# A pre-norm attention and feed-forward block on one core: order of the low parts of the transposed x1 at both ends of the run

**Profile.** How to read it: one execution, slowest core, us unless ns; L and a number is a source line. 1 busy time by engine, 2 the same in 40 slices (tenths; PEclk the granted TensorE clock), 3 DMA queues, 4 the chain that set the end, 5 groups by cost and what they waited for, 6 DMA issues and landing times.

```text
span 402.5 us, 8336 instructions
## 1 busy us (share of the span) xinstructions
PE 389.7 (97%) x3019; PEld 355.5 (88%) x3019; DVE 337.8 (84%) x831; ACT 289.7 (72%) x640; POOL 308.7 (77%) x320
## 2 busy tenths in 40 slices
PE   8898989999999999999999999999999999999896
PEld 7576879999898989989898998989899998988885
DVE  4999978988888888888888898798889887787985
ACT  2787687795968779595977869597776969584340
POOL 2596478889797888889697888969788896945391
PEclk9999999999999999999999999999999999999999
DMA  7420020504114050502305050220505020202023
GB/s 271 143 103 2 7 99 1 211 2 156 55 54 157 2 210 1 181 30 85 126 1 211 2 209 2 103 107 2 209 2 210 0 106 3 105 2 91 15 85 125
DMA packets 6536, 35.07 MB, mean 87 GB/s; under 512 B 928, under 2 KB 1888, under 8 KB 2656
## 3 DMA queue, kind: packets, MB, share of 16 engines
q1 hardware_dynamic: 6144, 34.21, 22.6%
q10 hardware_dynamic: 352, 0.33, 0.3%
HBM read 17.76 MB, written 16.78 MB: 86 GB/s over the span
## 4 chain that ended last, share of the span: by engine, by line
PE 87%; DVE 7%; issue 2%; ACT 2%; DMA 1%; POOL 1%; DVEq 0%; ACTq 0%; SPq 0%
PE acc L1133 44%; PE acc L1122 19%; PE stage L1082 13%; PE logit L1175 4%; PE spread L1201 3%; PE logit L1082 2%; DVE ln_stats L734 2%; DMA x_tok<-in_L_attn_x_dram 1%; DVE x1t_lo L678 1%; DVE w_sq L794 1%; DVE u_ch L816 1%; DVE ln_stats L867 1%; DVE xt_lo L678 1%; PE acc L1082 1%; ACT xn L549 0%
## 5 line engine op out<-in xcount | busy, mean ns | idle before, releaser
L351 POOL TENSOR_TENSOR x<-x,z_scaled 128x512 f32<-128x512 f32 x60 | 77.7, 1308 | 14.1 <-ACT z_scaled L519 14.1
L338 POOL TENSOR_TENSOR u_lo<-u_ch,u_hi 128x1024 fp32r<-128x1024 f32 x29 | 70.0, 2413 | 7.5 <-ACT u_hi L500 7.4
L343 POOL TENSOR_TENSOR x_tok<-x_tok,bias 128x2048 f32<-128x2048 f32 x16 | 73.9, 4624 | 0.0
L482 ACT ACTIVATE x1t_hi<-stage 128x1024 fp32r<-128x1024 f32 (+1 forms) x32 | 32.5, 1016 | 35.9 <-PE stage L1082 35.9
L1133 PE MATMUL acc<-wf_hi,x1t_hi 128*128 128x256 f32 x256 | 54.4, 294 | 0.5 <-DVE x1t_lo L678 0.5
L1133 PE MATMUL acc<-wo_hi,u_hi 128*128 128x256 f32 x256 | 54.0, 292 | 0.5 <-ACT z_scaled L519 0.4
L858 DVE TENSOR_TENSOR x<-x_tok,acc 128x512 f32<-128x512 f32 x64 | 42.3, 678 | 14.4 <-PE acc L1133 14.2
L369 POOL TENSOR_TENSOR ln_rstd<-ln_var,neg_half 128x8 f32<-128x8 f32 (+1 forms) x33 | 51.9, 1574 | 2.6
L1133 PE MATMUL acc<-wf_hi,x1t_lo 128*128 128x256 f32 x256 | 51.6, 283 | 0.0
L1133 PE MATMUL acc<-wo_hi,u_lo 128*128 128x256 f32 x256 | 51.5, 283 | 0.0
L1133 PE MATMUL acc<-wo_lo,u_hi 128*128 128x256 f32 x256 | 51.4, 282 | 0.0
(11 more groups left out here) (117 smaller groups left out, 908.7 us busy)
## 6 DMA issues: line engine op xcount, KB each, us to landing
x_tok<-in_L_attn_x_dram SPq DMA_DIRECT2D x15, 1024.0 KB, 5.6
out_dram<-x SPq DMA_DIRECT2D x15, 1024.0 KB, 4.2
x_tok<-in_L_attn_x_dram SPq DMA_DIRECT2D x2, 512.0 KB, 5.9
out_dram<-x SPq DMA_DIRECT2D x4, 256.0 KB, 2.5
raw_q<-in_L_attn_W_qkv_dram ACTq DMA_DIRECT2D x1, 256.0 KB, 5.4
raw_f<-in_L_ffn_weight_dram SPq DMA_DIRECT2D x1, 256.0 KB, 5.2
raw_o<-in_L_attn_W_out_dram SPq DMA_DIRECT2D x1, 256.0 KB, 5.5
bias<-in_L_attn_b_out_dram SPq DMA_DIRECT2D x1, 128.0 KB
```

What stands on the lines that cost most here:

```text
L338: nc.gpsimd.tensor_tensor(u_lo[:, c], u_ch[:, c], u_hi[:, c].bitcast(F32), ALU.subtract).then_inc(u_lo_ready, 1)
L343: nc.gpsimd.tensor_tensor(x_tok[:, slot], x_tok[:, slot], bias[:].unsqueeze(1).to_broadcast([P, TILES, D]), ALU.add).then_inc(biased, 1)
L351: nc.gpsimd.tensor_tensor(x1[:, q, pair], x1[:, q, pair], z_scaled[:, pair], ALU.add).then_inc(out_ready, 1)
```

**Timings so far.**

| what | value |
|---|---|
| median of 3 runs | 404.36 us (404.27 to 404.42) |
| the profiled execution | 404.24 us |
| span of the profiled execution | 402.5 us |
| PE busy | 389.7 us (97%) |
| DVE busy | 337.8 us (84%) |
| ACT busy | 289.7 us (72%) |
| POOL busy | 308.7 us (77%) |
| granted PE clock, mean | 0.998 of full speed |

**Computes.**

```python
def block(x, W_qkv, temp, W_out, b_out, weight, disha):
    w = heads(layernorm(x) @ W_qkv.T)                       # (B, 16, N, 16)
    wn = w / max(norm_over_tokens(w), 1e-12)
    Pi = softmax(sum(wn * wn, axis=-1) * temp, axis=heads)
    dots = sum_over_tokens(Pi / (sum(Pi) + 1e-8) * w * w)
    u = -(w * Pi) / (1 + dots)
    x1 = x + u @ W_out.T + b_out
    xh = layernorm(x1)
    z = xh @ weight.T + sum_over_groups_of_64(xh) @ disha
    return x1 + z
```

**Change tried.** Six places change.

- In the first regular step (i = 2), DVE writes the first half of `x1t_lo` of batch 0 ahead of `attention_u` of batch 1, where it was behind it. ACT does the second `normalise` of batch 2 ahead of `exponents(1)`.
- Behind the steps, for the last batch but one (b - 1), DVE writes the first half of `x1t_lo` and the third `residual` ahead of `attention_u(b, q, 0)`; its last four `second_stats` go between the hops of the second attention half and behind the second half of `x1t_lo`.
- PE does `ffn(b - 1, 0)` ahead of `spread_pi(b, 1)` and `stage_x1(b - 1, 1)`, where it was behind both.
- The last batch is transposed in four pairs, alternating between `spread` and `stage`, where it was one half and two pairs; ACT and DVE split it pair by pair, and the `ffn` of each pair waits for its own pair of `x1t_lo`.
- The rstd of the last batch but one is computed on POOL in two halves, as that of the last batch was, with the `split_u` of the last batch between them.
- Its first two `z_scaled` wait for the first half alone.

```diff
--- before.py
+++ after.py
@@ -401,19 +401,21 @@
             def step(i, s):
 
                 sums = there(i - 2) and not last(i - 2)
-                if last(i - 2):
-
-                    q = s % 2
-                    pool.wait_ge(last_stats_half, 1)
-                    half_rstd(0, q, ln2_stats, ln2, last_chain, last_rstd_half, slice(0, HT))
-                    pool.wait_ge(stats2_ready, B)
-                    half_rstd(1, q, ln2_stats, ln2, last_chain, rstd2_ready, slice(HT, TILES))
+                if i - 2 >= B - 2:
+
+                    b, q, n = i - 2, s % 2, i - B
+                    pool.wait_ge(last_stats_half, n + 1)
+                    half_rstd(2 * n, q, ln2_stats, ln2, last_chain, last_rstd_half, slice(0, HT))
+                    if last(i - 1):
+                        split_u(i - 1, 0)
+                    pool.wait_ge(stats2_ready, b + 1)
+                    half_rstd(2 * n + 1, q, ln2_stats, ln2, last_chain, rstd2_ready, slice(HT, TILES))
                 elif there(i - 2):
 
                     b, q = i - 2, s % 2
                     reach(pool, stats2_ready, b + 1)
                     half_rstd(b, q, ln2_stats, ln2, ln2_chain, rstd2_ready)
-                if there(i - 1):
+                if there(i - 1) and not last(i - 1):
                     split_u(i - 1, 0)
                 if sums:
                     result(i - 2, s % 2, 0)
@@ -510,7 +512,12 @@
 
             def save_z(b, q, k):
 
-                if k == 0:
+                if b == B - 2:
+                    if k == 0:
+                        act.wait_ge(last_rstd_half, 1)
+                    elif k == PAIRS // 2:
+                        act.wait_ge(rstd2_ready, b + 1)
+                elif k == 0:
                     reach(act, rstd2_ready, b + 1)
                 reach(act, out_ready, PAIRS * b + k + 1)
                 reach(act, z_done, PAIRS * b + k + 1)
@@ -601,10 +608,10 @@
             u_high_part(0, 1, 0)
             save_rows(1)
             u_high_part(0, 1, 1)
+            normalise(2, 0, 2, 1)
             exponents(1)
             pi_high(1)
             staged_hi(xt_staged, 5, half(xt_hi, 0), xt_hi_ready)
-            normalise(2, 0, 2, 1)
             save_pi_rows(1)
             own_rowsums(1)
             staged_hi(xt_staged, 6, half(xt_hi, 1), xt_hi_ready)
@@ -618,6 +625,11 @@
                     staged_hi(x1t_staged, 2 * (i - 2) + 1, half(x1t_hi, 0), x1t_hi_ready)
                     save_w(i, s % 2, 1)
                     save_w(i, s % 2, 2)
+                elif last(i - 2):
+                    for k in range(PAIRS):
+                        cols = slice(2 * k * P, (2 * k + 2) * P)
+                        staged_hi(x1t_pair_staged, k + 1, x1t_hi[:, :, cols], x1t_pair_hi,
+                                  (stage[:] if k % 2 else spread_halves)[:, :, 0:2 * P])
                 else:
                     staged_hi(x1t_staged, 2 * (i - 2) + 1, half(x1t_hi, 0), x1t_hi_ready)
                     if there(i):
@@ -625,12 +637,7 @@
                         save_w(i, s % 2, 1)
                 if last(i - 1):
                     u_high(i - 1, 0)
-                if last(i - 2):
-                    for k in range(PAIRS // 2, PAIRS):
-                        cols = slice(2 * k * P, (2 * k + 2) * P)
-                        staged_hi(x1t_pair_staged, k - 1, x1t_hi[:, :, cols], x1t_pair_hi,
-                                  (spread_halves if k == PAIRS // 2 else stage[:])[:, :, 0:2 * P])
-                else:
+                if not last(i - 2):
                     staged_hi(x1t_staged, 2 * (i - 2) + 2, half(x1t_hi, 1), x1t_hi_ready)
                 if there(i) and i > 2:
                     save_w(i, s % 2, 2)
@@ -835,7 +842,7 @@
             def last_result():
 
                 b, q = B - 1, (B - 1) % 2
-                dve.wait_ge(last_rstd_half, 1)
+                dve.wait_ge(last_rstd_half, 2)
                 for k in range(PAIRS):
                     if k == PAIRS // 2:
                         dve.wait_ge(rstd2_ready, B)
@@ -867,7 +874,7 @@
                 ins = nc.vector.bn_stats(ln2_stats[:, q, t], x1[:, q, t])
                 if t == TILES - 1:
                     ins.then_inc(stats2_ready, 1)
-                elif t == HT - 1 and last(b):
+                elif t == HT - 1 and b >= B - 2:
                     ins.then_inc(last_stats_half, 1)
 
             def softmax(i, s):
@@ -1007,9 +1014,9 @@
                 for n in range(3):
                     attention_hop(i - 1, 0, n)
                     second_stats(i - 2, s % 2, HT + 1 + n)
-                attention_u(i - 1, (s - 1) % 2, 0)
                 if i == 2:
                     staged_lo(x1t_hi_ready, 1, half(x1t_lo, 0), half(x1t_hi, 0), x1t_lo_ready)
+                attention_u(i - 1, (s - 1) % 2, 0)
 
                 staged_lo(x1t_hi_ready, 2 * (i - 2) + 2, half(x1t_lo, 1), half(x1t_hi, 1), x1t_lo_ready)
 
@@ -1050,30 +1057,42 @@
             attention_hop(b, 0, 1)
             second_stats(b - 1, 1 - q, 3)
             attention_hop(b, 0, 2)
+            staged_lo(x1t_hi_ready, 2 * (b - 1) + 1, half(x1t_lo, 0), half(x1t_hi, 0), x1t_lo_ready)
+            residual(b - 1, (b - 1) % RING, 2)
             attention_u(b, q, 0)
-            residual(b - 1, (b - 1) % RING, 2)
             residual(b - 1, (b - 1) % RING, 3)
-            staged_lo(x1t_hi_ready, 2 * (b - 1) + 1, half(x1t_lo, 0), half(x1t_hi, 0), x1t_lo_ready)
-            for t in range(HT, TILES):
-                second_stats(b - 1, 1 - q, t)
             attention_sums(b, q, 1)
             attention_hop(b, 1, 0)
+            second_stats(b - 1, 1 - q, HT)
+            attention_hop(b, 1, 1)
+            second_stats(b - 1, 1 - q, HT + 1)
+            attention_hop(b, 1, 2)
+            second_stats(b - 1, 1 - q, HT + 2)
             staged_lo(x1t_hi_ready, 2 * (b - 1) + 2, half(x1t_lo, 1), half(x1t_hi, 1), x1t_lo_ready)
-            attention_hop(b, 1, 1)
-            attention_hop(b, 1, 2)
+            second_stats(b - 1, 1 - q, HT + 3)
             attention_u(b, q, 1)
             split_u_parts(b, 1)
-            for k in range(PAIRS - 1):
-                x1_pair(b, k)
-            staged_lo(x1t_hi_ready, 2 * b + 1, half(x1t_lo, 0), half(x1t_hi, 0), x1t_lo_ready)
-            residual(b, b % RING, PAIRS - 1)
-            for k in range(PAIRS // 2, PAIRS):
+
+            def x1t_low(k):
+
                 cols = slice(2 * k * P, (2 * k + 2) * P)
-                staged_lo(x1t_pair_hi, k - 1, x1t_lo[:, :, cols], x1t_hi[:, :, cols], x1t_pair_lo,
-                          (spread_halves if k == PAIRS // 2 else stage[:])[:, :, 0:2 * P])
-                if k == PAIRS // 2:
-                    for t in range(TILES - 2, TILES):
-                        second_stats(b, q, t)
+                staged_lo(x1t_pair_hi, k + 1, x1t_lo[:, :, cols], x1t_hi[:, :, cols], x1t_pair_lo,
+                          (stage[:] if k % 2 else spread_halves)[:, :, 0:2 * P])
+
+            x1_pair(b, 0)
+            residual(b, b % RING, 1)
+            x1t_low(0)
+            second_stats(b, q, 2)
+            second_stats(b, q, 3)
+            residual(b, b % RING, 2)
+            x1t_low(1)
+            residual(b, b % RING, 3)
+            second_stats(b, q, 4)
+            second_stats(b, q, 5)
+            x1t_low(2)
+            second_stats(b, q, 6)
+            second_stats(b, q, 7)
+            x1t_low(3)
             last_result()
 
         @block.tensor
@@ -1144,8 +1163,10 @@
                     pe.wait_ge(out_ready, PAIRS * (b + 1) + 1)
                 else:
                     reach(pe, z_saved, PAIRS * b + 1)
-                if k >= PAIRS // 2 and last(b):
-                    pe.wait_ge(x1t_pair_lo, k - 1)
+                if last(b):
+                    if k == 0:
+                        pe.wait_ge(x1_ready, PAIRS * b + 3)
+                    pe.wait_ge(x1t_pair_lo, k + 1)
                 elif k % 2 == 0:
                     reach(pe, x1t_lo_ready, 2 * b + k // 2 + 1)
                 token_product((1 + k) % 3, x1t_hi, x1t_lo, wf_hi, wf_lo, k, z_done)
@@ -1338,18 +1359,23 @@
             stage_x1(b - 1, 0)
             project_y(b - 1, 2)
             project_y(b - 1, 3)
+            pe.wait_ge(x1_ready, PAIRS * (b - 1) + 3)
+            ffn(b - 1, 0)
             spread_pi(b, 1)
-            pe.wait_ge(x1t_lo_ready, 2 * (b - 1) + 1)
             stage_x1(b - 1, 1)
-            for k in range(PAIRS):
+            for k in range(1, PAIRS):
                 ffn(b - 1, k)
-            for k in range(PAIRS - 1):
-                project_y(b, k)
-            stage_x1(b, 0)
+            project_y(b, 0)
+            project_y(b, 1)
+            pe.wait_ge(x1t_lo_ready, 2 * (b - 1) + 2)
+            stage_x1_pair(b, 0, spread_halves)
+            project_y(b, 2)
+            stage_x1_pair(b, 1, stage)
             project_y(b, 3)
-
+            pe.wait_ge(x1t_pair_lo, 1)
             stage_x1_pair(b, 2, spread_halves)
             ffn(b, 0)
```

(1 more changed line is left out.)

**Effect.** The kernel needs nearly the same time, 0.41% less.

| what | before | after |
|---|---|---|
| median of 6 runs | 404.39 us (404.27 to 404.61) | 402.80 us (402.31 to 403.06) |
| the profiled execution | 404.24 us | 402.89 us |
| span of the profiled execution | 402.5 us | 401.1 us |
| PE busy | 389.7 us | 390.3 us |

The ratio of after to before is 0.9959, 95% interval 0.9948 to 0.9970: 1.6 us less, predicted were 1.3 us.

A forecast was written before the change was run, and what follows sets the result against it. The prediction took the kernel to be bound by PE, busy for 97% of the span. Its terms summed as 404.36 - 1.05 + 0.15 - 0.5 + 0.1 = 403.06; it predicted 403.1 us, range 402.6 to 403.8.

The forecast's parts named there:

- The front: Before batch 0's second x1 transpose: writing x1t_lo ahead of u_ch removes PE's 1.06 us wait, gaining 1.05 us through to the end.
- the one such place at the front: At the front, PE was said to stand idle in one place, 1.06 us before batch 0's second x1 transpose.
- The moved normalise: In the first regular step on ACT: said to lie off the path; no term in the sum.
- The end of batch 14: z's first product fills the 1.5 us wait, which returns before the third product; last y 0 to 0.3 us later, 0.15 summed.
- The halved rstd: Batch 14's rstd in halves: said to move nothing, since z_scaled stays behind u_hi on ACT.
- The four pairs: Last batch: four single pairs remove the 0.5 us wait, less about 0.1 for one more PE switch.
- The extra switch: Last batch: one more switch of PE between transposes and products, said to cost about 0.1 us.
- The way to a slower time: Last attention half waits for spread behind z's first product, y 1.5 us late, front's gain eaten: 405.5 us; slower: chance 0.05.

**Why the prediction's sum came out, and which of its terms were mis-sized.**

The main cause of the measured gain of 1.59 us (404.39 to 402.80 us) is that PE no longer waits in two places. In the first regular step, DVE now writes the low part of the transposed x1 before it turns to u_ch; alone, this swap took 404.33 us down to 403.13 us. In the last batch, four single pairs remove the wait ahead of z's first product; alone they brought 403.43 us. Both together, without the reordering of batch 14's end, gave 402.19 us.

- The front. Said was: the wait of 1.06 us before the second transpose of batch 0 goes, 1.05 us are gained, and nothing further on takes them back. The mechanism is right, and the middle of the kernel did hand the gain through: with the swap alone the last y came 1.18 us sooner (332.78 against 333.96 us from the first transpose of batch 0). The term was too small: the two transposes of batch 0 stood 4.87 us apart before and 3.68 after, so 1.19 us. That this was the one such place at the front does not hold: PE also stood 1.21 us before a projection at 12.88 us and 0.41 us before the first transpose of batch 0 at 50.41 us. The change touches neither, so the sum is not affected.
- The moved normalise was said to lie off the path. It was never run alone. With the normalise moved, the distance of the two transposes is the same 3.68 us as without, so no effect of it shows.
- The end of batch 14. Said was: z's first product fills the 1.5 us wait, but the time comes back as a wait before z's third product, since DVE's work up to the last u_ch starts the last y, and y comes 0.15 us later. The wait did come back (1.4 us), and y came later by 0.26 us with this part alone (334.22 against 333.96 us from the first transpose of batch 0), and by 0.24 us in the changed kernel against the kernel with the swap and the four pairs only. That is more than the 0.15 us of the sum, and within the 0 to 0.3 us that were said. That DVE's chain sets y is shown by adding to it: three more statistics, 1.0 us of DVE, made the stretch from the last batch's first spread to its y 0.97 us longer (15.38 against 14.41 us). The halved rstd let the z_scaled of batch 14's first pair go early (378.33 us, before the last u_hi; 381.38 us in the kernel before), but y waited for the second pair's, which on ACT stands behind u_hi, as was said. The halved rstd was not tried by itself.
- The four pairs. Said was 0.5 us for the wait, less 0.1 for one more switch of PE between transposes and products. This is the term that was furthest off: it measured 0.75 us in the traces (13.86 us from the last y to the last matmuls before, 13.11 after) and 0.90 us in the median of that part alone. The listed wait of 0.51 us was taken for the cost. The start of the product moved from 1.11 to 0.36 us behind the start of the transposes. The extra switch did cost about what was said: the first pair of matmuls behind transposes takes 0.32 us from start to start, the later ones 0.24. But two groups of four transposes took 0.36 + 0.35 us where one group of eight had taken 0.79, which gives the same 0.08 us back.
- The way to a slower time was that the last attention half waits for the spread behind z's first product and y starts 1.5 us late. That wait did appear, but DVE stood idle for 0.46 us only: `residual` and `attention_u`, 374.19 to 376.07 us in the changed kernel, were still running when the spread started at 375.87.

The sum was 1.05 - 0.15 + 0.4 = 1.3 us; by the traces it is 1.19 - 0.26 + 0.75 = 1.7 us, by the medians 1.6. Both gains were too small, by 0.14 and 0.35 us, for one and the same reason: a listed wait understates its cost. The cost of the reordering was too small by about 0.1 us, and this error hid part of the other two. So the mechanism carried the prediction, and that the number was off by only 0.3 us is in part luck.

The two traced spans differ by only 1.4 us, because some time was lost ahead of the change. PE's warm-up transposes of the identity matrix, 44 of them and the same in both kernels, took longer in that execution, and the first transpose of x1 came 0.34 us later (50.75 against 50.41 us).

**What to carry to other kernels.**

When the busiest engine waits, look at what its releaser does just before the awaited operation: an independent operation there, whose own reader comes later, can change places with it (here the reader of u_ch came 1.2 us after u_ch's new end). Size the gain by the distance of starts with and without the wait, not by the listed idle time: the listed end of TensorE's operations lies behind the point at which the next one can begin (0.60 against 0.36 us here). Work moved into a wait of the busiest engine gains nothing when a chain on another engine sets the next start; add a known piece of work to that chain to see whether it does.

**What the runs showed of the hardware.**

The clock of TensorE fell behind a wait in a kernel that is otherwise at full clock. With six more statistics on DVE, PE waited 3.41 us ahead of z's third product of batch 14, and the granted clock went from 1.00 to 0.50, that is from 2.4 to 1.2 GHz, within the wait (1.00 up to 381.0 us, 0.50 from 381.5 us on; the wait ended at 381.75) and stayed there for some 6 us while PE was busy again. With the wait of 1.4 us in the changed kernel, and in the one traced execution with a wait of 2.4 us, the stretches from 370 to 396 us all read 1.00. A delay of 2.0 us on DVE so cost about 2.7 us: 405.77 us is 1.13 above the kernel before in the same call, the changed kernel was 1.59 below it. The Trainium skill, "TensorE: Matmul & The Clock Gate", Part 1, section "What's actually happening", says that "the default state is throttled, and activity releases the throttle"; the fall to 0.50 in the idle time, and the return while PE worked, agree with it. The clock also falls behind PE's last matmul: in the kernel before, whose last pair started at 398.23 us, it read 1.00 up to 400.5 us and 0.50 from 401.0 us on. That lowers the mean of that trace to 0.998 and costs nothing, as PE has no work left.

The start of the same program differs between executions. The first timeline row is of before, the second of after:

```profile
1.66 6.61 PE L1082 MATMUL spread<-ident 128*128 128x128 f32 x44 [1.66 <-POOL ident L327]
```

```profile
1.66 7.78 PE L1101 MATMUL spread<-ident 128*128 128x128 f32 x44 [1.66 <-POOL ident L327]
```

The 44 transposes at the start took 6.39 to 7.87 us in the traces of this study, and the first transpose of x1 came at 50.08 to 50.85 us. The granted clock reads 1.00 in all of these stretches, so the cause of the difference stays open; in the stretch from 4 to 8 us PE started 35 matmuls in the one execution and 24 in the other. A difference of some 0.3 us between two single executions of this kernel says nothing unless it is counted from a mark behind the start, and near the place in question: between 50 and 370 us, too, two traces with the same instructions differed by 0.46 us.

A wait costs PE more than its listed idle time: 0.75 us for a listed 0.51, and 1.19 us for a listed 1.06. The Trainium skill, "TensorE: Matmul & The Clock Gate", section "Step-by-step: what each phase is for", describes that the drain of one matmul overlaps the fill of the next. The rows agree: four transposes are listed with 0.60 us, and their successor began 0.36 us behind their start where nothing held it. The starts in these rows are recorded, while the ends of matmuls are modelled.
